# Cross attention with a mixture-of-experts layer: a new instruction order on all engines, another way to mark the chosen experts, a later load of three weights

### What is the reference?

```python
x = x + attention(layernorm(x), mask, ctx, Wq, Wk, Wv, Wo, gate)   # x: 32 x 128 x 512
x = x + experts(layernorm(x), router_w, w1, w2)

def attention(h, mask, adapter, ...):            # 32 heads of 16, 128 queries
    q, k, v = split(h @ Wq), split(h @ Wk), split(h @ Wv)
    q, k = rope(q), rope(k)
    own = softmax(q @ k.T / 4 + mask) @ v
    a_k, a_v = split(adapter @ Wk), split(adapter @ Wv)     # 128 adapter rows
    return (own + tanh(gate) * softmax(q @ a_k.T / 4) @ a_v) @ Wo

def experts(h, ...):                             # 4096 tokens, 8 experts, 2 each
    vals, idx = top_k(h @ router_w.T, 2)
    # silu(h @ gate) * (h @ up) @ w2 of both experts, weighted by softmax(vals)
```

### Which lines change?

The task lists of all five engines are written in another order. A batch's tasks move by some places against those of its neighbours, and the walk has two steps fewer. The two PSUM banks that the projections share are given out anew (`home`), and the waits of the TensorE tasks follow that. The chosen experts are marked by VectorE's `max_index` on the eight sorted logits and one comparison with a row of 0 to 7, in place of nine small operations. At the start, three of the four projection weights and the padding of the lists are loaded after the first turning of x is issued.

```diff
--- before.py
+++ after.py
-    home = dict(q=0, k=1, ak=0, v=0, avp=1, o=1, router=1, places=1, mturn=1)
+    home = dict(q=0, k=1, ak=0, v=1, avp=0, o=0, router=0, places=1, mturn=1)
...
-        for i in range(NB + 11):
+        for i in range(NB + 9):
             step(i)
...
             sp.dma_start_transpose(turned(xT), rows(xcs)).then_inc(x_T.sem, 16)
+            if n.n == 0:
+                load_late()
...
+        def load_weight(n):
+            sp.dma_start(keep["stage"](n), dram["w"][n]).then_inc(wt_in[n].sems[0], 16)
+
+        def load_late():
+
+            for n in (1, 2, 3):
+                load_weight(n)
+            sp.wait_ge(pad_on.sem, 1)
+            sp.dma_start(dram["lists"].rearrange("(k q) n -> k (q n)", k=P), on[:, :]).then_inc(list_pad.sem(A0), 16)
...
         load_x(A0)
-        for k, n in enumerate((0, 1, 2, 3)):
-            stage = keep["stage"](n)
-            sp.dma_start(stage, dram["w"][n]).then_inc(wt_in[n].sems[0], 16)
-            if k == 0:
-                load_c(A0)
-                sp.dma_start(rope[:, :, :], dram["rope"]).then_inc(const_in.sems[0], 16)
-                sp.dma_start(tg[:, :], dram["gate"].to_broadcast([P, NH])).then_inc(const_in.sems[0], 16)
-                sp.dma_start(rwf[:, :, :], dram["router"]).then_inc(const_in.sems[0], 16)
+        load_weight(0)
+        load_c(A0)
+        sp.dma_start(rope[:, :, :], dram["rope"]).then_inc(const_in.sems[0], 16)
+        sp.dma_start(tg[:, :], dram["gate"].to_broadcast([P, NH])).then_inc(const_in.sems[0], 16)
+        sp.dma_start(rwf[:, :, :], dram["router"]).then_inc(const_in.sems[0], 16)
+        load_w(A0)
         load_m(A0)
-        load_w(A0)
-        sp.wait_ge(pad_on.sem, 1)
-        sp.dma_start(dram["lists"].rearrange("(k q) n -> k (q n)", k=P), on[:, :]).then_inc(list_pad.sem(A0), 16)
...
         def step(i):
-            run(turn_out, i - 6)
-            run(store_out, i - 7)
-            run(next_w, i - 2)
-            run(next_c, i - 2)
-            run(next_m, i - 3)
+            run(turn_x, i - 2)
             run(turn_q, i - 3, 0)
             run(turn_k, i - 3, 0)
             run(turn_ak, i - 3, 0)
             run(load_residual, i - 5)
-            run(turn_x, i - 2)
             run(turn_h, i - 6)
             run(store_h, i - 6)
+            run(turn_k, i - 3, 1)
+            run(next_x, i)
             run(turn_q, i - 3, 1)
-            run(next_x, i)
-            run(turn_k, i - 3, 1)
             run(turn_ak, i - 3, 1)
+            run(next_c, i - 1)
+            run(turn_out, i - 5)
+            run(next_w, i)
+            run(store_out, i - 6)
+            run(next_m, i - 2)
...
         def step(i):
-            run(q_sum, i - 5)
-            run(w_low, i - 5)
-            run(paths_added, i - 7, 0)
-            run(k_sum, i - 5)
-            run(q_low, i - 5)
-            run(k_low, i - 5)
-            run(paths_added, i - 7, 1)
-            run(x_low, i - 4)
-            run(enter_lists, i - 11)
-            run(h_scale, i - 8)
-            run(x_scale, i - 3)
-            run(paths_added, i - 7, 2)
-            run(paths_added, i - 7, 3)
-            run(out_low, i - 7)
-            run(ctx_lo, i - 4)
+            run(h_scale, i - 7)
+            run(paths_added, i - 6, 2)
+            run(paths_added, i - 6, 3)
+            run(w_low, i - 2)
+            run(ctx_lo, i - 3)
+            run(q_sum, i - 3)
+            run(out_low, i - 6)
+            run(x_low, i - 2)
+            run(paths_added, i - 5, 0)
+            run(enter_lists, i - 8)
+            run(k_sum, i - 3)
+            run(q_low, i - 3)
+            run(paths_added, i - 5, 1)
+            run(k_low, i - 3)
+            run(x_scale, i - 1)
...
         def step(i):
-            run(values_T, i - 7, 1)
-            run(q_high, i - 5)
-            run(seed_direct, i - 6, 2)
-            run(exps, i - 7, 4)
-            run(ak_high, i - 5)
-            run(k_high, i - 5)
-            run(exps, i - 7, 5)
-            run(seed_turned, i - 7, 3)
-            run(seed_direct, i - 6, 3)
-            run(values_T, i - 7, 2)
-            run(exps, i - 7, 6)
-            run(x_high, i - 4)
-            run(w_slice, i - 4)
             run(exps, i - 7, 7)
+            run(values_T, i - 7, 3)
+            run(own_values, i - 5)
             run(seed_turned, i - 6, 0)
             run(seed_direct, i - 5, 0)
-            run(values_T, i - 7, 3)
+            run(adapter_values, i - 5)
             run(exps, i - 6, 0)
             run(h_high, i - 8)
+            run(w_slice, i - 3)
             run(exps, i - 6, 1)
-            run(own_values, i - 5)
             run(seed_turned, i - 6, 1)
-            run(adapter_values, i - 5)
+            run(seed_direct, i - 5, 1)
             run(values_T, i - 6, 0)
+            run(exps, i - 6, 2)
+            run(out_hi, i - 7)
+            run(router_exp, i - 9)
             run(ctx_hi, i - 4)
-            run(exps, i - 6, 2)
-            run(seed_direct, i - 5, 1)
-            run(out_hi, i - 7)
             run(exps, i - 6, 3)
-            run(router_exp, i - 9)
             run(seed_turned, i - 6, 2)
+            run(exps, i - 6, 4)
+            run(x_high, i - 3)
+            run(values_T, i - 6, 1)
+            run(seed_direct, i - 5, 2)
+            run(exps, i - 6, 5)
+            run(ak_high, i - 4)
+            run(seed_turned, i - 6, 3)
+            run(q_high, i - 4)
+            run(exps, i - 6, 6)
+            run(seed_direct, i - 5, 3)
+            run(values_T, i - 6, 2)
+            run(k_high, i - 4)
...
-            for k in range(2):
-                dve.tensor_scalar(key[:, k, :], lg[:, :], top[:, k:k + 1], -float(NE), ALU.is_equal,
-                                  ALU.mult).then_inc(r_pick.sem, 1)
-                dve.wait_ge(r_pick.sem, r_pick.at(n, 2 + 4 * k))
-                dve.tensor_tensor(key[:, k, :], key[:, k, :], iota8[:, :], ALU.add).then_inc(r_pick.sem, 1)
-                dve.wait_ge(r_pick.sem, r_pick.at(n, 3 + 4 * k))
-                if k:
-                    dve.scalar_tensor_tensor(out=key[:, k, :], in0=oh[:, 0, :], scalar=2.0 * NE,
-                                             in1=key[:, k, :], op0=ALU.mult, op1=ALU.add).then_inc(r_pick.sem, 1)
-                    dve.wait_ge(r_pick.sem, r_pick.at(n, 8))
-                dve.tensor_reduce(lowest[:, k:k + 1], key[:, k, :], AX.X, ALU.min).then_inc(r_pick.sem, 1)
-                dve.wait_ge(r_pick.sem, r_pick.at(n, 4 + 5 * k))
-
-                dve.tensor_scalar(oh[:, k, :], iota8[:, :], -float(NE), lowest[:, k:k + 1], ALU.add,
-                                  ALU.is_equal).then_inc(r_pick.sem, 1)
-                dve.wait_ge(r_pick.sem, r_pick.at(n, 5 + 5 * k))
+        def router_pick(n):
+
+            dve.max_index(first[:, :], top[:, :], lg[:, :]).then_inc(r_pick.sem, 1)
+            dve.wait_ge(r_pick.sem, r_pick.at(n, 2))
+            dve.tensor_copy(chosen_at[:, :], first[:, 0:2]).then_inc(r_pick.sem, 1)
+            dve.wait_ge(r_pick.sem, r_pick.at(n, 3))
+            dve.tensor_tensor(oh[:, :, :], iota8[:, :].unsqueeze(1).to_broadcast([P, 2, NE]),
+                              chosen_at[:, :].unsqueeze(2).to_broadcast([P, 2, NE]),
+                              ALU.is_equal).then_inc(r_pick.sem, 1)
+            dve.wait_ge(r_pick.sem, r_pick.at(n, 4))
...
         def step(i):
+            run(neg_max, i - 4)
+            run(neg_rest, i - 4)
+            run(stats_h, i - 6)
+            run(turned_max, i - 4)
+            run(normal, i - 5, 2)
+            run(norm_h, i - 6)
             run(maxima, i - 3, 0, 0)
-            run(router_weights, i - 8)
             run(h_low, i - 6)
-            run(normal, i - 5, 3)
-            run(router_rows, i - 8)
+            run(router_counts, i - 7)
             run(maxima, i - 3, 0, 1)
             run(norm_x, i - 1)
-            run(router_top, i - 7)
+            run(normal, i - 5, 3)
             run(rotate_q, i - 2)
             run(maxima, i - 3, 1, 0)
+            run(router_weights, i - 7)
             run(normal, i - 4, 0)
+            run(router_rows, i - 7)
+            run(router_logits, i - 6)
             run(maxima, i - 3, 1, 1)
             run(rotate_k, i - 2)
+            run(router_top, i - 6)
+            run(router_pick, i - 6)
             run(maxima, i - 3, 2, 0)
+            run(ak_low, i - 2)
+            run(maxima, i - 3, 2, 1)
             run(normal, i - 4, 1)
-            run(maxima, i - 3, 2, 1)
-            run(ak_low, i - 2)
+            run(stats_x, i)
+            run(maxima, i - 3, 3, 0)
             run(residual, i - 5)
-            run(maxima, i - 3, 3, 0)
-            run(stats_h, i - 5)
             run(maxima, i - 3, 3, 1)
-            run(router_logits, i - 6)
-            run(neg_max, i - 3)
-            run(neg_rest, i - 3)
-            run(turned_max, i - 3)
-            run(normal, i - 4, 2)
-            run(norm_h, i - 5)
-            run(stats_x, i)
-            run(router_counts, i - 7)
...
```

(82 more changed lines are left out.)

### What did one profiled run look like?

One profiled execution on the slowest core, in us unless ns is written; L12 is line 12 of the kernel. 1 busy time (PEld: TensorE's weight loads), 2 busy tenths in 40 slices (PEclk: granted clock), 3 DMA queues, 4 the chain that ended last, 5 costly groups with the idle time before them and its releaser, 6 DMA issues. The chain is left out here.

```text
span 1690.4 us, 46452 instructions
## 1 busy us (share of the span) xinstructions
PE 1481.5 (88%) x16909; PEld 855.0 (51%) x16910; DVE 1018.6 (60%) x2755; ACT 1016.4 (60%) x1332; POOL 818.1 (48%) x991
## 2 busy tenths in 40 slices
PE   3899959999999899998999899964199999999996
PEld 1455524555555455554555455542056666666664
DVE  5567837777878777777788778863533333333332
ACT  4588836777778676776778677861244434434432
POOL 5354635554555445554456445622244444444443
PEclk9999988999999899999999999996599999999998
DMA  5556745667666666677675757544334444544443
GB/s 180 99 107 141 153 56 109 136 120 123 122 135 122 116 110 129 127 120 117 111 149 113 122 113 131 101 86 114 104 59 87 85 79 85 87 79 83 87 80 56
DMA packets 368119, 183.20 MB, mean 108 GB/s; under 512 B 323216, under 2 KB 327312, under 8 KB 367440
## 3 DMA queue, kind: packets, MB, share of 16 engines
q1 hardware_dynamic: 349808, 143.59, 44.6%
q0 software_dynamic: 18144, 37.31, 12.5%
HBM read 69.61 MB, written 35.72 MB: 62 GB/s over the span
## 5 line engine op out<-in xcount | busy, mean ns | idle before, releaser
L772 DVE TENSOR_REDUCE mx<-md 128x8 f32<-128x1024 f32 x256 | 312.5, 1221 | 156.6 <-PE md L1060 153.9
L631 ACT ACTIVATE pr<-st 128x1024 f32<-128x1024 f32 x256 | 260.6, 1018 | 156.2 <-PE st L1090 110.1
L1405 PE MATMUL y<-w1s,hgT 128*128 x1704 | 281.6, 316 | 3.5 <-ACT hgT L1319 3.5
L1405 PEld LDWEIGHTS y<-w1s,hgT 128*128 128x128 f16 x1704 | 165.1, 99 | 96.2 <-issue 3.9
L1060 PE MATMUL md<-qkk 64*128 64x128 f16 x2048 | 104.3, 223 | 81.9 <-DMA qkk<-ks 58.8
L1105 PE MATMUL av<-pr,vv 128*17 128x128 f32 x4096 | 168.4, 284 | 7.3 <-ACT pr L631 7.3
L1319 ACT ACTIVATE hgT<-px 128x1024 f16<-128x1024 f16 x71 | 72.6, 1023 | 154.1 <-PE px L1395 154.1
L1424 PE MATMUL y<-w2s,yT 128*128 (+1 forms) x639 | 150.3, 379 | 0.9 <-DVE yT L1383 0.9
L600 ACT ACTIVATE md<-msk 128x1024 f32<-128x1024 f32 x128 | 130.5, 1020 | 28.1 <-DVE mx L772 27.8
L608 ACT ACTIVATE st<-msk 128x1024 f32<-128x1024 f32 x128 | 131.8, 1030 | 4.7
L1382 DVE COPY yT<-py 128x256 f16<-128x256 f16 x142 | 40.3, 284 | 149.8 <-PE py L1414 149.8
(11 more groups left out here) (191 smaller groups left out, 2958.1 us busy)
## 6 DMA issues: line engine op xcount, KB each, us to landing
wst<-in_w SPq DMA_DIRECT2D x32, 352.0 KB, 3.6
xin<-in_x SPq DMA_DIRECT2D x32, 256.0 KB, 3.2
cin<-in_ctx SPq DMA_DIRECT2D x32, 256.0 KB, 4.0
xres<-in_x SPq DMA_DIRECT2D x32, 256.0 KB, 6.0
h_pairs<-ohs SPq DMA_DIRECT2D x32, 256.0 KB, 2.3
out<-x SPq DMA_DIRECT2D x32, 256.0 KB, 2.7
msk<-in_mask SPq DMA_DIRECT2D x32, 128.0 KB, 2.0
lrow<-lists SPq DMA_DIRECT2D x71, 1.0 KB, 3.5
```

The costliest lines, as they stand in the source:

```text
L631: act.activation(pr[:, :, :, :], st[:, :, :, :], ACT.Exp).then_inc(p_ex.sem, 1)
L772: dve.tensor_reduce(mx[:, 2 * path:2 * path + 2, 4 * o:4 * o + 4], md[:, :, :, :], AX.X, ALU.max).then_inc(d_max.sem, 1)
L1405: i = pe.matmul(y1[s.par][j][:, 0:F], hgT[:, s.par, a, c, :], w, start=(n == 0), stop=(n == 11))
```

### How fast was the old version?

| | |
|---|---|
| median of 3 executions | 1706.09 us (1702.99 to 1708.22) |
| profiled execution, its own time | 1692.2 us |
| its span | 1690.4 us |
| mean granted TensorE clock | 0.937 |
| busy TensorE / VectorE / ScalarE / GpSimd | 88% / 60% / 60% / 48% |
| TensorE busy, 400 to 600 us | 184.45 of 200 us, clock 0.95 |
| TensorE busy, 1150 to 1210 us | 9.91 of 60 us |

### Faster or slower?

Change in run time: -6.0%.

| | before | after |
|---|---|---|
| median | 1705.91 us (1702.99 to 1708.22) | 1606.76 us (1598.10 to 1610.79) |
| ratio after / before | | 0.9402, 95% interval 0.9362 to 0.9442 |
| profiled execution, own time / span | 1692.2 / 1690.4 us | 1610.79 / 1609.0 us |
| granted TensorE clock, mean | 0.937 | 0.963 |

A forecast was written before the change was run, and what follows sets the result against it. Attention keeps TensorE over 90% busy, so only its waits and clock can be won. Gains of 29, 10, 2 and 1 us less 15 us sum to 27 us, or 1679 us, shaded to 1682 us (1648 to 1724).

The forecast's parts named there:

- half of the wait recovered: TensorE's wait for a new batch's turned k, 58.8 us in all: 0.4 us more cover would recover half, 29 us.
- A third of the slow projection, 10 us: Projection behind the wait for k, 461 ns a matmul against 380, 31 us in all: a third won, 10 us.
- x's turning ahead frees the DMA engines for k: x's turning, issued ahead of the critical pair, should leave the DMA engines freer, though may cost; no size of its own.
- No values product between the turned maxima and the scores, minus 15 us: First scores after the turning of the maxima lose the values product between: about 0.5 us a batch, 15 us lost.
- The experts' choice, 2 us: Shorter choice on VectorE, two 487 ns operations and more freed per batch: perhaps 2 us, only in the end chain.
- the start, 1 us: Start of the kernel: the earlier x gives about 1 us.
- The other side: x's turning delays q and k transposes, k's wait doubles, clock falls: near 1750 us; slower in all had chance 0.28.

### Why was the prediction wrong?

I forecast 1682 us (1648 to 1724) and the change gave 1606.76 us, a ratio of 0.9402 (0.9362 to 0.9442). The side was right. The main cause I didn't see.

**The main cause.** GpSimd writes the chosen tokens into the expert lists with two indirect stores a batch. In the kernel before they started in the midst of SyncE's transposes of q, k and adapter k, the first of them 0.05 us ahead of that of k. A transpose of k beside a store landed 6.2 us after issue, in median, and one without a store near 3.5 us. TensorE stood 2.3 us a batch waiting for k, and its granted clock was 0.95 in the steady stretch against 1.00 after the change. The change moved the stores 7 to 8 us ahead of those transposes. With this one line moved and all else as before, the kernel took 1593.72 us, 0.9386 of the time before; with the stores put back among the transposes in the changed kernel it took 1683.63 us, 0.9881. With one store among them and one ahead it took 1645.46 us.

**The failed step: half of the wait recovered.** I read 58.8 us of waits for k's transposes, took their landing as given, and looked only for cover: what TensorE does between the last turned scores, behind which the transposes are issued, and the first direct product, which needs k. I counted 0.4 us more cover. Even that was misread. Both orders have one transposing of the values and one turning of the maxima there; the new one adds a direct product and takes away the counts, which are about as long. Before, the scores ended at 511.40 us and the direct product began at 517.95, and TensorE worked in between for all but 1.14 us, 5.41 us. After, the rows read:

```profile
646.62 0.39 PE L1092 MATMUL st<-mT,hsel 64*128 64x128 bf16 x8
...
648.77 0.63 PE L1107 MATMUL av<-pr,vv 128*17 128x128 f32 x16 [0.28 <-ACT pr L638]
...
652.59 0.40 PE L1087 MATMUL st<-qkk 64*128 64x128 f16 x8 [0.38 <-DVE mT L805]
...
653.05 0.39 PE L1062 MATMUL md<-qkk 64*128 64x128 f16 x8
```

That is 6.04 us, of which 0.66 us were waits: 5.38 us of work, so no cover was gained. I never asked why k needed 5 us to land. The wait went from 45.6 us (300 to 980 us, 20 batches) to nothing, since the landing fell to 3.2 us. The evidence was in the trace that I had: k landed in 3.6 us from 100 to 200 us, when no list was yet written, and in 5.0 us later; in the steady stretch it took 6.2 us beside a store and 3.5 us elsewhere; batches took 30.4 us early and 34.2 us later.

**A third of the slow projection, 10 us.** The projection of the adapter rows to v took 461 ns a matmul against 380 for its sister, and I took a third of these 31 us as won. The mechanism was right and the size too small. Its 384 matmuls went from 461 ns to 394 ns, which is 26 us, and the mean granted clock between 300 and 980 us from 0.95 to 1.00 of 2.4 GHz. The clock followed the waits for k: in that stretch, with these gone, the projection is back at 380 ns.

**x's turning ahead frees the DMA engines for k.** I had read the DMA transpose of x, issued ahead of those of q and k, as room for k. Wrong. With x turned behind q and k in the changed kernel no wait for k came back; the kernel took 1639.80 us because q now waited for x, 20.4 us between 300 and 980 us. The place of x serves q, in an order in which the projection to q comes early.

**No values product between the turned maxima and the scores, minus 15 us.** I expected the scores to wait for the maxima. Right: the waits for the maxima (`mT`) are 8.5 us in 22 batches, 0.4 us each, or 12 us over 32 batches. Waits of 12.4 us for exponentials came with it, which I hadn't counted. The kernel in its order before with only the stores moved has neither and takes 30.7 us a batch against 31.1. So beyond the stores' place the new order as a whole won nothing that these runs can tell apart.

**The experts' choice, 2 us, and the start, 1 us.** The choice alone, `max_index` in the kernel before, gave 0.9930 (0.9902 to 0.9959), about 10 us. By the trace it gave nothing in the end chain: the changed kernel takes 587.8 us from the last batch's projection to the end, and the kernel before 586.9. The first batch began 2.8 us earlier, at 40.6 us. The later load of three weights alone doesn't do that: in the order before, with that load, `max_index` and the stores moved, it began at 44.3 us, later than the 43.4 us of the kernel before.

**The other side.** I feared that x's turning, ahead of q and k in the same queue, would make the wait for k nearly 4 us a batch. Nothing of it showed: the wait for k is gone.

On shared DMA engines the Trainium skill, page "DMA: Bandwidth & Descriptors", section "Queues, rings and completion order", says: each DMA engine goes round the queues that it has work for and takes a whole packet from one before it turns to the next. The trace agrees that two queues are served side by side, as the stores' packets, on q0, run among those of the transposes, on q1. It doesn't bear the turns out as the main cause of the delay: k's last data packet starts 2.8 us after issue with or without stores near it, and what comes late is the landing behind it.

### What carries over to other kernels?

When an engine waits for a transfer, compare the time from issue to landing of that transfer in the stretch where it is waited for with a quiet stretch of the same trace, and list what every engine's queue starts within that time; a store of a few bytes counts there. Move the small transfer before the order of anything else: here one moved line gave as much as new orders for five engines. Here a lower clock behind the waits was part of their price, and came back with them.

### What did the runs show of the hardware?

Two indirect stores of 128 rows of 8 bytes each are nothing by bytes or by share of the DMA engines. They are q0 here, and the three transposes of one batch in the kernel before, 511.5 to 517.1 us, are q1 (packets, MB, share of 16 engines):

```profile
q1 hardware_dynamic: 3168, 0.79, 77.5%
q0 software_dynamic: 64, 0.00, 1.2%
```

Yet beside them, from 500 to 700 us, k's transposes landed 1.5 us later in median than in the run with only the stores moved (5.0 against 3.5 us), adapter k's 2.7 us (6.2 against 3.5) and x's 1.8 us (6.8 against 5.0).

The data are hardly slower. With the stores moved away, the first 5.6 us after the issue of q moved as much: 3169 packets on q1, nearly all of them below 512 bytes, as all of those above are.

What comes late is the landing, the rise of the semaphore for which TensorE waits. From 300 to 980 us, the last data packet of k starts 2.8 us after issue in both kernels, in median, and k lands 3.0 us behind it with a store near and 0.7 us without. Adapter k lands 3.6 us behind its last packet with stores and 0.7 us without; its packets themselves end 0.7 us later. These medians are from the trace's packet records, counting 1,024 packets of 256 bytes for each transpose.

Moved, the same stores are issued at 499.9 and 501.3 us. Their packets run from 501 to 504 us, when the engines have little else to do, and no wait of TensorE comes of them (time, busy us by engine, clock, DMA share, GB/s):

```profile
501.00:502.00 1.00, 1.00 (x11) 0.47 (x6) 0.92 (x2) 0.99 (x1) 0.69 (x2) 1.00 0.43 149
502.00:503.00 1.00, 1.00 (x6) 0.42 (x5) 1.00 (x3) 0.98 (x2) 0.98 (x2) 1.00 0.02 1
```

The mean share of the queue understates such stores: one of them was worth 2.0 us a batch and the second 1.5 us. What in a store holds the landing of the other queue's transfers back stays open. The Trainium skill's page "DMA: Bandwidth & Descriptors", section "Specifications", says that the engines read, modify and write for transfers under 512 bytes. The stores' rows of 8 bytes fall under it, and so do the transposes' packets of 256 bytes; no run here had larger rows to compare.
